# Scores of one attention unit laid between the transposes of another

### Which function is being tuned?

```python
q = l @ Wq
kv = jnp.concatenate([x, l], axis=1) @ Wkv       # 77 + 512 tokens
k, v = jnp.split(kv, 2, axis=-1)
q, k, v = (to_heads(q), to_heads(k), to_heads(v))
w = jnp.einsum('bhqd,bhkd->bhqk', q * scale, k * scale)
w = jax.nn.softmax(w.astype(jnp.float32), axis=-1).astype(q.dtype)
out = jnp.einsum('bhqk,bhkd->bhqd', w, v)
```

### What does the change do?

The two passes of the scores of unit u+2 no longer stand ahead of the transposes of unit u: the high pass comes after its first transpose and the low pass after its second. The three other transposes follow. The scores' own wait for the exponentials is gone except for the first two units of a batch; the wait for a free bank of the first piece now stands ahead of the scores.

```diff
-                    def scores(turn, u):
-                        n = b * BU + turn * U + u
+                    def score_pass(turn, u, part):
                         pair, i, j = u // PU, u % PU // 2, u % 2
-                        if u % PU == 0:
+                        if u % PU == 0 and part == 0:
                             hold(pe, q_placed, (b * HP + turn * 2 + pair + 1) * PARTS)
-
-                        hold(pe, expd, n + 1)
-                        for part, q in enumerate((q_high, q_low)):
-                            for keys in (slice(0, SEQ), slice(SEQ, EVEN_KEYS)):
-                                ins = nc.tensor.matmul(S(u, keys), q[:, pair, j, i * P:(i + 1) * P],
-                                                       k_stack[:, (turn * 2 + pair) * 2 + j, keys], start=(part == 0), stop=(part == 1))
-                        ins.then_inc(scored, 1)
+                        for keys in (slice(0, SEQ), slice(SEQ, EVEN_KEYS)):
+                            ins = nc.tensor.matmul(S(u, keys), (q_high, q_low)[part][:, pair, j, i * P:(i + 1) * P],
+                                                   k_stack[:, (turn * 2 + pair) * 2 + j, keys], start=(part == 0), stop=(part == 1))
+                        if part == 1:
+                            ins.then_inc(scored, 1)
+
+                    def first_scores(u):
+                        hold(pe, expd, b * BU + u + 1)
+                        score_pass(0, u, 0)
+                        score_pass(0, u, 1)
...
-                    def turn_probs(turn, u, first):
+                    def turn_and_score(turn, u, first, last):
                         n = b * BU + turn * U + u
+
                         hold(pe, expd, 2 + n + 1)
                         for c in range(CH):
+                            if 1 <= c <= 2:
+                                ahead(lambda turn, u: score_pass(turn, u, c - 1), turn, u + 2, last)
                             if c in (0, SPLIT):
                                 part = "last" if c else "first"
                                 place_free(turn, first, part, u)
...
-                            ahead(scores, turn, u + 2, last)
-                            turn_probs(turn, u, first)
+                            turn_and_score(turn, u, first, last)
```

More of the change, by code:

```diff
@@ L1928, in _ @@
                     hold(pe, dve_copied, b * DVE_OUT + dve_upto[GROUPS - 5])
-                    scores(0, 0)
-                    scores(0, 1)
+                    first_scores(0)
+                    first_scores(1)
                     hold(pe, act_copied, b * ACT_OUT + ACT_OUT)
```

### What did one profiled run look like?

One profiled execution on the slowest core, in us unless ns is written; L12 is line 12 of the kernel. 1 busy time (PEld: TensorE's weight loads), 2 busy tenths in 40 slices (PEclk: granted clock), 3 DMA queues, 4 the chain that ended last, 5 costly groups with the idle time before them and its releaser, 6 DMA issues. The chain is left out here.

```text
span 2053.4 us, 45283 instructions
## 1 busy us (share of the span) xinstructions
PE 1795.3 (87%) x13820; PEld 1322.8 (64%) x13820; DVE 1284.3 (63%) x2903; ACT 1044.3 (51%) x2165; POOL 690.9 (34%) x648
## 2 busy tenths in 40 slices
PE   5679889888999997998999899899969979999654
PEld 3557655687888894886687588678745633333554
DVE  5633477528988886664665566466488777776432
ACT  4133356236666655553755555465437526666322
POOL 2000011026777763451353255235221031120065
PEclk9879989889999998999999999999989969999777
DMA  2300000000000000000000000000030000000022
GB/s 72 141 1 0 0 1 0 1 1 1 1 2 1 1 1 1 2 1 3 1 1 1 2 2 0 3 2 1 2 112 0 1 0 1 1 1 1 1 61 61
DMA packets 18806, 25.07 MB, mean 12 GB/s; under 512 B 2043, under 2 KB 15807, under 8 KB 17855
## 3 DMA queue, kind: packets, MB, share of 16 engines
q1 hardware_dynamic: 17599, 20.66, 2.9%
q0 software_dynamic: 1024, 2.10, 0.4%
HBM read 17.64 MB, written 5.11 MB: 11 GB/s over the span
## 5 line engine op out<-in xcount | busy, mean ns | idle before, releaser
L2060 DVE TENSOR_REDUCE l2x_neg_max<-ps 128x1 f32<-128x589 f32 x256 | 195.6, 765 | 168.5 <-PE ps L1868 166.8
L1436 POOL TENSOR_TENSOR l1f_sums<-l1f_sim 128x2048 f32<-128x2048 f32 x64 | 238.4, 3736 | 104.7 <-DVE l1f_chosen L1585 88.9
L1469 PE MATMUL ps<-l1f_diagonal,l1f_chosen 128*128 128x128 f32 x2048 | 239.6, 277 | 24.5 <-DVE l1f_chosen L1585 15.2
L1469 PEld LDWEIGHTS ps<-l1f_diagonal,l1f_chosen 128*128 128x128 f32 x2048 | 234.5, 193 | 35.5 <-DVE l1f_chosen L1585 18.1
L2009 ACT COPY l2x_probsT<-ps 128x256 f32<-128x256 f32 x256 | 95.8, 374 | 218.8 <-PE ps L1896 217.5
L1896 PE MATMUL ps<-ident,product_keys 128*128 128x128 f32 (+1 forms) x1280 | 200.4, 280 | 6.3 <-DVE l2x_probsT L2066 4.3
L2001 ACT ACTIVATE product_keys<-ps,l2x_neg_max 128x589 f32<-128x589 f32 x256 | 194.3, 759 | 5.8 <-DVE l2x_neg_max L2060 4.1
L1789 POOL TENSOR_TENSOR l2x_q_low<-early_experts,l2x_q_high 64x512 fp32r<-64x512 f32 x128 | 163.3, 1276 | 97.1 <-ACT l2x_q_high L1975 71.4
L2659 DVE TENSOR_REDUCE l3f_neg_max<-ps 128x2 f32<-128x1024 f32 x128 | 153.7, 1223 | 62.8 <-PE ps L2542 59.0
L1585 DVE SCALAR_TENSOR_TENSOR l1f_chosen<-l1f_sums,l1f_top,ps 128x1024 f32<-128x1024 f32 x128 | 157.5, 1271 | 33.5 <-ACT ps L1533 32.7
L1913 PE MATMUL ps<-l2x_probsT,product_keys 128*64 128x128 f32 (+1 forms) x2560 | 168.3, 277 | 6.6 <-ACT l2x_probsT L2009 3.4
(11 more groups left out here) (439 smaller groups left out, 3435.8 us busy)
## 6 DMA issues: line engine op xcount, KB each, us to landing
early_experts<-in_l0f_w SPq DMA_DIRECT2D x2, 1024.0 KB
early_experts<-in_l3f_w SPq DMA_DIRECT2D x1, 2048.0 KB, 7.6
product_keys<-in_l3f_w SPq DMA_DIRECT2D x1, 2048.0 KB, 12.5
sorted_rows<-zeros SPq DMA_DIRECT2D x1, 1472.0 KB, 16.4
l3m_rows<-sorted_rows SPq DMA_DIRECT2D x4, 320.0 KB, 4.7
product_keys<-in_l1f_wq SPq DMA_DIRECT2D x1, 1024.0 KB, 7.1
product_keys<-in_l1f_wqT SPq DMA_DIRECT2D x1, 1024.0 KB, 9.0
sorted_y<-l3m_y SPq DMA_DIRECT2D x2, 512.0 KB, 3.2
```

What stands on the lines that cost most here:

```text
L1436: nc.gpsimd.tensor_tensor(sums[:, n % SUM_SLOTS].rearrange("p h (i j) -> p h i j", i=K), sim[:, t % 2, h:h + 2, :].unsqueeze(3).broadcast_ ...
L1469: ins = nc.tensor.matmul(TURNED[:, c * P:(c + 1) * P], chosen[:, n % CHOSEN_SLOTS, h % 2, c * P:(c + 1) * P], diagonal[:, t % 2, h, :], st ...
L2060: nc.vector.tensor_reduce(neg_max[:, u % 2:u % 2 + 1], S(u), AX.X, ALU.max, negate=True).then_inc(maxed, 1)
```

### How fast was the old version?

| | |
|---|---|
| time, median of 3 runs | 2053.43 us (2048.7 to 2053.75) |
| profiled execution | 2055.26 us, span 2053.4 us |
| TensorE matmuls busy | 1795.3 us, 87% of the span |
| VectorE, ScalarE, GpSimd busy | 63%, 51%, 34% |
| transposes of the probabilities (L1896) | 1280 matmuls |
| mean granted TensorE clock | 0.934 |

### Did it help?

The edit cost 1.7% of the run time.

The changed kernel takes 2084.82 us (median of 4 runs, 2083.3 to 2087.61), the kernel before 2051.06 us (2048.11 to 2053.75): 1.66% slower, ratio 1.0166, 95% interval 1.0143 to 1.0188.

A forecast was written before the change was run, and what follows sets the result against it. The prediction took TensorE as always at work, with its waits for VectorE's copies on the path. Losses of 19 and 22 us summed to 41, cut to 37 for absorption: 2090 us, between 2062 and 2112.

The forecast's parts named there:

- Nothing gained or lost by the interleaving itself: In TensorE's loop, switching between score passes and transposes costs nothing, as arithmetic per unit stays the same: zero us.
- The unit behind the inverses of the sums: Its first transpose waits for a copy, with the scores now behind it: 0.8 us later in 28 places, 22 us.
- The three other pairs of each eight units: Later scores delay VectorE's maxima and first-piece copy, so the fourth transpose waits 0.2 us more: 96 places, 19 us.
- The sum, 41 us, cut to 37 for slack: Whole kernel: both bank-wait losses add to 41 us; some may be absorbed, so 37 us slower.
- The other side: One wait fewer per unit frees 0.17 us of TensorE's issue per pair: 22 us gained, 2032 us; chance of faster 0.11.

### Why was the prediction right?

The kernel became 33.8 us slower, from 2051.06 to 2084.82 us; 2090 was forecast, with 2062 to 2112 as the range. The main cause is the place of the transposes' waits for PSUM banks. TensorE turns each unit's probabilities (one head, 128 queries) in five transposes, into three banks that are used in rotation. VectorE frees a bank by a copy that stands behind the maxima of the scores two units on; the change puts the first transpose, with its bank wait, ahead of those scores, and completes the scores two transposes later. Matmuls waited 48.7 us for these copies after the change and 4.3 before. With the bank wait alone moved ahead of the scores, and no matmul moved, the kernel took 2087.38 us; with the scores alone told complete two transposes later, it took 2078.3; with both score passes ahead of the transposes again in the one unit of eight that waits longest, the changed kernel took 2065.88.

- **Nothing gained or lost by the interleaving itself.** Nearly right: a transpose and a score pass take some 0.04 us less together than apart (third point), and with only the units interleaved whose lateness delays no awaited copy, the kernel took 2053.96 us against 2049.23 (ratio 1.0019, 1.0005 to 1.0034), with the loop as long as before in the profiled executions (655.9 and 656.3 us).
- **The unit behind the inverses of the sums, which are turned once in eight units: 28 places of 0.8 us, 22 us.** The wait and its size were right, and the count was four short. The stretch from the first turned inverse to the second, which holds this unit, went from 3.12 to 3.92 us, in 28 places 22.4 us. The weight loads there stood 1.13 us instead of 0.29, for the copy, which the scores no longer covered. The kernel hands out the three banks in a fixed order, so the same unit waits also in the first eight units of each of the four batches, where no inverse is turned: 1.34 us instead of 0.51, which is 3 us more.
- **The three other pairs of each eight units: 96 places of 0.2 us, 19 us.** The reason was right and the size was not: the stretches that hold 72 of these places lost 7.6 us, 0.1 us each (the 24 others lie outside these stretches). The 0.2 us was the time of two transposes, by which the scores were to be late. Told late alone, with the old order of matmuls, they did start the maxima 0.24 us later, 1.23 us after a pair's first weights where it was 0.99 before, and cost 17 us in these stretches. What I missed is that the new order gives some of it back: a transpose and a score pass took 0.40 us there by the weight loads (1071.96 to 1072.36), and apart 0.34 and 0.1. The maxima started 1.11 us after the pair's first weights, 0.12 later than before, and the fourth transpose 2.46 us after them instead of 2.34. Estimated from this, 72 places of 0.12 us are 8.6 us. In the unit that begins a new pair of heads the gap at the fourth transpose was also partly replaced by one ahead of the scores. This split is read from the rows of single pairs and was not tried by itself. (The late fourth transpose is that of the even unit; I had called it the odd turn.)
- **The sum, 41 us, cut to 37 for slack.** The cut happened to go the right way; no wait was named for it. By the stretches the terms are 22 and 8, with 3 us in the four places that were not counted. That the total came within 5 us is in part luck: the late scores were taken too dear, and the four places and the cut made up for some of it.
- **The other side: fewer waits free 0.17 us a pair, 2032 us.** The gap behind the sums stayed at 0.17 us (1071.96 us), so nothing came free there.

Both waits, 1.13 us at the first transpose of that unit and 0.38 us at the fourth transpose of the other pairs, are of the kind that the Trainium skill, Perfetto Trace Analysis, section Optimization Strategy, calls consistent bubbles: a gap that repeats on the engine that should be busy, which, it says, can mean that there is not enough SBUF or PSUM for the next tile. The trace agrees in part: both gaps recur in every eight units, at transposes whose bank, of only three in rotation, had not been copied out. But the banks were as many before, with 4.3 us of such waits instead of 48.7; the order of the work made the difference. The Trainium skill, PSUM — Partial Sum Buffer, section Engine vs sequencer instructions, says that VectorE's queue is strictly first in, first out, and that matmuls start in program order. The trace agrees here as well: the copy of the first piece, whose input was ready (ScalarE was copying the unit's later piece from 1064.15 us on), started at 1064.45 us behind the maxima of 1063.76, and the scores, which needed nothing of it, waited behind the first transpose until 1065.15.

### What carries over to other kernels?

Before two streams are interleaved on an in-order engine, list the waits of each: a wait that the other stream used to fill becomes idle time once it stands ahead of that stream, here 0.8 us in each of 32 places. Then follow what is completed later through the next engine's own order; here maxima that came 0.12 us late lengthened a bank wait, because a copy stood behind them. And look at the awaited engine first: in the kernel before, with only the copy put ahead of the maxima on VectorE, the time was 2038.17 us against 2049.23, a gain of 0.5%.

### What I had not expected of the hardware

A score pass between transposes is no dearer than apart: a transpose and a pass (two matmuls, 512 and 78 columns) took 0.40 to 0.41 us in the new order (weights at 1071.96, 1072.36, 1072.77 us), and in the old one a pass 0.34 (1059.76 to 1060.10) and a transpose 0.1. And idle time can stand where no releaser accounts for it: with the bank wait moved ahead of the scores, the weight loads stood 0.54 us before the first scores of a new pair of heads, until 1068.87, although the division that frees the bank was done at 1068.00; before the change there was no gap at that place. The cause of it was not tried.
